# Decoder layer on one core: weight conversion inside turn 0, masks copied into the score banks, sums over keys with stationary probabilities

## What was changed

- The conversion of the QKV weights moves into turn 0 of the pipeline, in three parts, and the loads of these weights are issued by ScalarE's queue; the words for two unpack batches are loaded ahead.
- The unpack turns are 0, 1, 2, 3, 15 and 16 (before 0, 1, 2, 15, 16 and 17). A batch's codes are made at the start of VectorE's turn; the scaling of the down rows goes from VectorE to ScalarE.
- Of eight mask matmuls a turn, six become ScalarE copies of the mask into the score bank, and the score matmuls add to it.
- The sums over keys take the probabilities as the stationary operand and v with a column of ones as the moving one, head by head. The denominators' matmuls, two ScalarE copies and five transposes go.
- The statistics of the third layer norm are made in the turns, one pass each. Several steps of a turn change place on every engine.

```diff
         FIRST, LAST = 4, NB - 1
-        BATCH_TURNS = (0, 1, 2, NB - 1, NB, NB + 1)
...
+
+
+        def weight_cols(u):
...
+            return u % KD, slice(u // KD * D, (u // KD + 1) * D)
+
+        def pe_weights(pe, part):
+
+            pe.wait_ge(loaded[("wq", "wk", "wv")[part]], 16)
+            for u in range(KD * part, KD * (part + 1)):
+                if u >= 4:
+                    pe.wait_ge(*w_dve.after(0, f"w{u - 4}"))
...
+                k, cols = weight_cols(u)
+                act.wait_ge(*w_pe.after(0, f"w{u}"))
+                nc.scalar.mul(w_high[:, k, cols], banks[4 + u % 4][:], W_UNIT).then_inc(w_act.sem, 1)
...
+            for u in range(KD * part, KD * (part + 1)):
+                k, cols = weight_cols(u)
+                dve.wait_ge(*w_act.after(0, f"w{u}"))
+                nc.vector.scalar_tensor_tensor(w_low[:, k, cols], banks[4 + u % 4][:], W_UNIT, w_high[:, k, cols],
+                                               ALU.mult, ALU.subtract).then_inc(w_dve.sem, 1)
...
                 s = score[j % 2][:].rearrange("p (h k) -> p h k", h=4)
-                nc.tensor.matmul(s, ident16, bc(mask_qk, 1, 4), start=True, stop=False, skip_group_check=True)
+                if j < 2:
+                    nc.tensor.matmul(s, ident16, bc(mask_qk, 1, 4), start=True, stop=False, skip_group_check=True)
                 for i in range(4):
                     last = nc.tensor.matmul(s[:, i, :], q_stack[0:3 * HD, 4 * j + i, :], k_stack[0:3 * HD, 4 * j + i, :],
                                             start=False, stop=(i == 3), skip_group_check=True)
...
                 s = score[j % 2][:].rearrange("p (h q) -> p h q", h=4)
-                nc.tensor.matmul(s, ident16, bc(mask_kq, 1, 4), start=True, stop=False, skip_group_check=True)
                 for i in range(4):
                     last = nc.tensor.matmul(s[:, i, :], k_stack[:, 4 * j + i, :], q_stack[:, 4 * j + i, :],
                                             start=False, stop=(i == 3), skip_group_check=True)
+                last.then_inc(a2_pe.sem, 1)
+            def self_sums(r, bank):
+
+                for i in range(8):
+                    h = 8 * r + i
+                    last = nc.tensor.matmul(bank[:, (HD + 1) * i:(HD + 1) * (i + 1)], prob[:, h // 4, h % 4, :], v[:, h, :],
+                                            start=True, stop=True)
                 last.then_inc(a2_pe.sem, 1)
...
+            if first(t):
+                pe_weights(pe, 0)
...
+            if first(t):
+                pe_weights(pe, 1)
...
+                if first(t):
+                    pe.wait_ge(*w_dve.after(0, "w3"))
             project(0, q0, (0,))
...
+            if first(t):
+                pe_weights(pe, 2)
+            if exists(a):
+                pe.wait_ge(*a2_dve.after(a, "qs1"))
+                pe.wait_ge(*a2_act.after(a, "ks1"))
+                pe.wait_ge(*a2_act.after(a, "seed2"))
+                self_scores(2)
...
+            if exists(a):
+                pe.wait_ge(*a2_act.after(a, "seed3"))
+                self_scores(3)
...
+            if exists(a):
+                pe.wait_ge(*a2_act.after(a, "seed_t2"))
+                self_scores_t(2)
+                pe.wait_ge(*a2_act.after(a, "seed_t3"))
+                self_scores_t(3)
+                pe.wait_ge(*a2_act.after(a, "e1"))
                 pe.wait_ge(*last_user((a1_dve, a + 1, "bk"), (a2_dve, a - 1, "att")))
-                for j in range(4):
-                    for i in range(4):
-                        last = nc.tensor.matmul(q1[HD * i:HD * (i + 1), j * P:(j + 1) * P], v[:, 4 * j + i, :],
-                                                prob[:, j, i, :], start=True, stop=True, tile_position=(0, HD * i))
-                last.then_inc(a2_pe.sem, 1)
+                self_sums(0, q1)
+            if exists(c):
+                pe.wait_ge(*a3_dve.after(c, "m2"))
+                cross_scores(3)
+            if exists(a):
                 pe.wait_ge(*a2_act.after(a, "e3"))
                 pe.wait_ge(*(unpacked(t, "down") if batch(t) is not None else a2_act.after(a, "max")))
-                for j in range(4):
-                    for i in range(4):
-                        last = nc.tensor.matmul(t0[HD * i:HD * (i + 1), 0:P], ones_a[:, j, :],
-                                                prob[:, j, i, :], start=(j == 0), stop=(j == 3), tile_position=(0, HD * i))
-                last.then_inc(a2_pe.sem, 1)
-            if exists(c):
-                pe.wait_ge(*a3_dve.after(c, "m2"))
-                cross_scores(3)
-            if exists(a):
-                pe.wait_ge(*a2_act.after(a, "o"))
-                for j in range(4):
-                    last = nc.tensor.transpose(q1[:, j * P:(j + 1) * P], o_t[:, j, :], ident)
-                last.then_inc(a2_pe.sem, 1)
+                self_sums(1, t0)
...
-            if exists(a):
-                pe.wait_ge(*a2_act.after(a, "den"))
-                nc.tensor.transpose(t0[:, 0:P], den_t[:], ident).then_inc(a2_pe.sem, 1)
+            if has_tile(t, 1):
+                gate_up_transposes(1)
...
+        def dve_mean(dve, b, mv, var):
+
+            dve.wait_ge(*f_dve.after(b, "stats"))
+            dve.wait_ge(*n_dve.after(b - 1, "z"))
+            dve.nop(nofuse=True)
+            nc.vector.bn_aggr(mv[:], stf[:, b, :]).then_inc(n_dve.sem, 1)
+            dve.wait_ge(*n_dve.after(b, "mean_var"))
+            nc.vector.tensor_scalar_add(var[:], mv[:, 1:2], LN_EPS).then_inc(n_dve.sem, 1)
...
             if batch(t) is not None:
-                unpack(0)
+                dve.wait_ge(*i_words(batch(t)))
+                dve.wait_ge(*u1_pe.after(batch(t) - 1, "gu"))
+                dve.wait_ge(*u1_act.after(batch(t) - 1, "rows"))
+                codes(dve, batch(t), magnitude, sign, u_dve)
+            if first(t):
+                dve.wait_ge(loaded["x_first"], 16)
+                dve_stats(dve, 0, ln_dve, st1, mv1, var1)
+                dve_scale(dve, 0, ln_dve, ln_pool, z1[:], mv1, rstd1)
+                dve_weights(dve, 0)
...
+            if exists(t - 4):
+                dve.wait_ge(*a4_pool.after(t - 4, "x"))
+                nc.vector.bn_stats(stf[:, t - 4, :], x_all[:, t - 4, :]).then_inc(f_dve.sem, 1)
...
             if exists(a):
-                dve.wait_ge(*a2_pe.after(a, "db"))
...
+                dve.wait_ge(*a2_pe.after(a, "pv0"))
+                dve.wait_ge(*a2_pe.after(a, "pv1"))
...
+                halves = [bank[:, 0:8 * (HD + 1)].rearrange("p (h d) -> p h d", h=8) for bank in (q1, t0)]
+                for r in (1, 0):
+                    last = nc.vector.reciprocal(inv1[:, 8 * r:8 * (r + 1)], halves[r][:, :, HD])
+                last.then_inc(a2_dve.sem, 1)
                 dve.wait_ge(*a2_dve.after(a, "inv"))
...
+                for r in (1, 0):
+                    nc.vector.tensor_tensor(att1[:, 8 * r:8 * (r + 1), :], halves[r][:, :, 0:HD],
+                                            bc(inv1[:, 8 * r:8 * (r + 1)], 2, HD), ALU.mult).then_inc(a2_dve.sem, 1)
...
+            def seed(j, mask):
+
+                nc.scalar.copy(score[j % 2][:].rearrange("p (h k) -> p h k", h=4), bc(mask, 1, 4)).then_inc(a2_act.sem, 1)
+
...
+            if has_tile(t, 0):
+                act.wait_ge(*u_dve.after(batch(t), "code3"))
+                act.wait_ge(*u0_pe.after(batch(t) - 1, "down"))
+                down_rows(dn_rows, 0, first_tile(batch(t)) + 0).then_inc(u0_act.sem, 1)
+            if has_tile(t, 1):
+                act.wait_ge(*u_dve.after(batch(t), "code3"))
+                act.wait_ge(*u1_pe.after(batch(t) - 1, "down"))
+                down_rows(dn_rows, 1, first_tile(batch(t)) + 1).then_inc(u1_act.sem, 1)
...
+            if exists(a):
+                act.wait_ge(*a2_dve.after(a, "m0"))
+                seed(2, mask_qk)
...
+                act.wait_ge(*a2_dve.after(a, "m1"))
+                seed(3, mask_qk)
...
+            if exists(a):
+                act.wait_ge(*a2_dve.after(a, "m2"))
+                seed(0, mask_kq)
+                act.wait_ge(*a2_dve.after(a, "m3"))
+                seed(1, mask_kq)
...
+                act.wait_ge(*a2_act.after(a, "e0"))
+                seed(2, mask_kq)
+                act.wait_ge(*a2_act.after(a, "e1"))
+                seed(3, mask_kq)
...
-            if exists(a):
-                act.wait_ge(*a2_pe.after(a - 1, "ob"))
-                act.wait_ge(*a2_pe.after(a, "pv"))
-                nc.scalar.copy(o_t[:].rearrange("p j q -> p (j q)"), q1[:]).then_inc(a2_act.sem, 1)
-                act.wait_ge(*a2_pe.after(a - 1, "db"))
-                act.wait_ge(*a2_pe.after(a, "den"))
-                nc.scalar.copy(den_t[:], t0[:, 0:P]).then_inc(a2_act.sem, 1)
```

More of the change, by code:

```diff
@@ L97, with __init__ @@
     AHEAD = 3
-    def __init__(self, sem, names, ahead=AHEAD, unit=1):
+    def __init__(self, sem, names, ahead=AHEAD, unit=1, first=0):
         self.sem = sem
@@ L103, in __init__ @@
         self.unit = unit
+        self.first = first
```

(159 more changed lines are left out.)

329 lines of the change are left out of this document (166 added, 163 removed).

## The computation

```python
x = x + _L0_attn_ref(_layernorm(x), Wqkv_w, Wqkv_b)        # 16 heads of 32, rotary, causal
x = x + _L0_xattn_ref(_layernorm(x), ctx_512, ctx_512)     # 32 query heads, 8 key/value heads of 16
x = x + _L0_ffn_ref(_layernorm(x), gate_up_packed, gate_up_scales, down_packed, down_scales)  # hidden 1408

# _L0_attn_ref, after the rotary embedding
scores = jnp.einsum('bthd,bshd->bhts', q, k * scale)
scores = scores + causal_mask                              # triu(-10000, 1)
attn = jax.nn.softmax(scores, axis=-1)
out = jnp.einsum('bhts,bshd->bthd', attn, v)

# _L0_ffn_ref
gate, up = (gate_up[..., :I], gate_up[..., I:])
y = jnp.einsum('bsi,hi->bsh', jax.nn.silu(gate) * up, w_down)
return y / jnp.sqrt(jnp.mean(y * y, axis=-1, keepdims=True) + EPS)
```

## Baseline

| what | us |
|---|---|
| median of three runs (lowest, highest) | 810.04 (809.83, 815.39) |
| the profiled execution, its span | 812.14, 809.7 |
| busy in the span: TensorE | 721.3 (89%) |
| busy: VectorE, ScalarE, GpSimd | 576.7, 438.0, 368.8 |
| mean granted TensorE clock | 0.957 of full speed |
| mean of a ScalarE exponential, 128x512 (L855) | 0.596 |
| mean of a ScalarE copy, 128x128, of the denominators (L943) | 0.266 |
| idle time of VectorE from 150 to 300 us before L695 (the maxima), ended by TensorE L387 | 11.1 |

### Its profile

How to read it: one execution, slowest core, us unless ns; L and a number is a source line. 1 busy time by engine, 2 the same in 40 slices (tenths; PEclk the granted TensorE clock), 3 DMA queues, 4 the chain that set the end, 5 groups by cost and what they waited for, 6 DMA issues and landing times. The chain is left out here.

```text
span 809.7 us, 16403 instructions
## 1 busy us (share of the span) xinstructions
PE 721.3 (89%) x5774; PEld 411.8 (51%) x5774; DVE 576.7 (71%) x977; ACT 438.0 (54%) x695; POOL 368.8 (46%) x389
## 2 busy tenths in 40 slices
PE   4587999999999999999896564988999989999997
PEld 3255555555655555555463331323555545555575
DVE  4698977788877878777888863766865776655631
ACT  3144666666566666566564623676445654554441
POOL 0224334443434444344432311799655656566551
PEclk9799999999999999999997766999999999999999
DMA  8600000000000000000000000000000000000111
GB/s 279 211 9 3 12 2 2 1 0 1 1 0 1 0 1 1 0 1 1 2 11 5 4 1 0 2 0 1 0 1 1 1 0 18 36 0 1 40 57 61
DMA packets 17336, 15.53 MB, mean 19 GB/s; under 512 B 10751, under 2 KB 11018, under 8 KB 17294
## 3 DMA queue, kind: packets, MB, share of 16 engines
q1 hardware_dynamic: 17294, 14.98, 5.9%
HBM read 10.59 MB, written 4.19 MB: 18 GB/s over the span
## 5 line engine op out<-in xcount | busy, mean ns | idle before, releaser
L1231 DVE SCALAR_TENSOR_TENSOR gate<-bank,s_gu,gate 128x512 f32<-128x512 f32 x132 | 99.0, 750 | 83.4 <-PE bank L1193 68.7
L1192 PE MATMUL bank<-w_high,v_gu 128*128 128x512 f16 x352 | 136.5, 388 | 11.1 <-DVE w_low L654 4.4
L1193 PE MATMUL bank<-w_low,v_gu 128*128 128x512 f16 x352 | 134.4, 382 | 0.0
L703 DVE TENSOR_REDUCE xneg_max<-bank 128x8 f32<-128x1024 f32 x64 | 78.3, 1224 | 13.2 <-PE bank L416 12.5
L860 ACT ACTIVATE xprob<-bank 128x1024 f32<-128x1024 f32 x64 | 65.6, 1026 | 34.1 <-PE bank L423 34.1
L1192 PEld LDWEIGHTS bank<-w_high,v_gu 128*128 128x128 f16 x352 | 34.4, 98 | 92.1 <-DVE gate L1231 25.0
L1349 POOL TENSOR_TENSOR up_last<-up,up_last 128x512 f32<-128x512 f32 x44 | 56.7, 1289 | 52.5 <-ACT up_last L1269 52.5
L1269 ACT ACTIVATE up_last<-bank,s_gu 128x512 f32<-128x512 f32 x44 | 30.4, 690 | 91.4 <-PE bank L1193 91.4
L1157 PE MATMUL bank<-wd_high,h_high 128*128 128x512 f32 x132 | 75.6, 573 | 2.7 <-DVE gate L1231 2.7
L659 POOL TENSOR_TENSOR rstd<-var,neg_half 128x1 f32<-128x1 f32 x40 | 23.5, 588 | 118.5 <-DVE var L621 118.5
L371 PE MATMUL bank<-w_high,z_high 128*128 128x512 f16 x192 | 75.2, 392 | 1.5 <-DVE z_low L744 1.5
(11 more groups left out here) (149 smaller groups left out, 1625.9 us busy)
## 6 DMA issues: line engine op xcount, KB each, us to landing
out<-ctx_all SPq DMA_DIRECT2D x16, 256.0 KB, 2.0
x_all<-in_x SPq DMA_DIRECT2D x1, 3584.0 KB, 21.1
raw_w<-in_L_attn_Wqkv_w SPq DMA_DIRECT2D x3, 1024.0 KB, 8.7
bias<-in_L_attn_Wqkv_b SPq DMA_DIRECT2D x1, 768.0 KB, 12.7
words<-in_L_ffn_gate_up_packed SPq DMA_DIRECT2D x11, 64.0 KB, 2.1
x_all<-in_x SPq DMA_DIRECT2D x1, 512.0 KB, 11.7
xq_stack<-xmax_rows SPq DMA_DIRECT2D x32, 4.0 KB, 1.7
words<-in_L_ffn_down_packed SPq DMA_DIRECT2D x11, 32.0 KB, 2.2
```

Source lines behind the costliest of these rows:

```text
L703: nc.vector.tensor_reduce(xneg_max[:].rearrange("p (u h) -> p u h", u=2)[:, :, XG * j:XG * (j + 1)], x01[:].rearrange("p (u g k) -> p u g ...
L1192: nc.tensor.matmul(unit_bank(n, m)[:], values, z_high[:, n % 2, g, :], start=True, stop=False)
L1193: nc.tensor.matmul(unit_bank(n, m)[:], values, z_low[:, n % 2, g, :], start=False, stop=True).then_inc(t_pe.sem, 1)
L1231: nc.vector.scalar_tensor_tensor(acc[:, slot, :], unit_bank(n, m)[:], s_gu[:, w * IT:(w + 1) * IT, :][:, it, g:g + 1], acc[:, slot, :], AL ...
```

## Measured

Slower: a run takes 2.6% more time than it did.

| | median, us | lowest to highest |
|---|---|---|
| before | 809.93 | 808.51 to 815.39 |
| after | 831.54 | 828.64 to 835.61 |

The ratio is 1.0264, 95% interval 1.0202 to 1.0326: slower, where 782 us had been forecast. The profiled execution took 829.26 us, its span is 827.2 us.

The account below looks back on a forecast made before the run. TensorE was taken to bound the steady turns. From 810 us, 15 came off for the turns, 9 for the front and 5 for the drain, with 1 added for turn 3: near 782 us, range 764 to 802.

Parts of the forecast that it names:

- What leaves TensorE comes off the end, as long as the other two keep up.: Steady turns: TensorE, busy 148.08 of 150 us, sets the time; net 1.0 us a turn, 14 to 16 us over sixteen.
- The extra batch costs 1 us in turn 3, and turns 1 and 2 lose nothing.: Turn 3: the unpack batch moved there from the drain gives 1 us back; no loss was entered for turns 1 and 2.
- The new sums are near neutral, 1.8 to 2.6 us a turn.: Sums over keys: 32 passes of 0.055 to 0.08 us each replace 2.4 us a turn, near nothing gained.
- Six masks off TensorE give 1.3 us a turn, with 0.5 for new stalls.: Each turn: six of eight mask matmuls, 0.21 us each, leave TensorE; 0.5 us is deducted for the maximum-copy-matmul chain.
- The front gives 9 us.: Before the first projection, at 28.67 us: loads and normalisation overlap with the conversion, taking 9 us off.
- The drain gives 5 us.: From 435 to 480 us: one unpack batch leaves, down-row scaling goes to ScalarE, statistics are ready; 5 us off.
- The way to the other side: Slower case: full fp32 loads, 4.2 us a turn, plus 2 us waiting on copies; about 825 us, chance of slower 0.06.

## Review

### Why the prediction was wrong

The main cause: all of the change that is neither sums nor masks, above all the new order of steps in a turn and the unpack, loses 32 us by itself. The kernel with only that of the change (old sums, all masks on TensorE) took 842.16 us against 809.91; turns 1 to 4 lost 24.4 us of it and turns 5 to 14 lost 11.1, in the steady turns as idle time of TensorE with the same busy time a turn (24.1 and 24.0 us). The copied masks win 13 us back (829.28 with them). With the new sums as well it is 831.54 us, 2 us more (844.72 against 842.16 with all masks on TensorE), which the runs do not part from nothing; by the traces they cost 8.8 us in turns 5 to 14, and the stretch from turn 15 to the gate/up block gave 5.3 of it back. The new sums cost 37 us in the old order (846.96 us), but in the new one they fill waits that the old sums have (16.3 of 235 us, against 3.1), so the two losses are not added. The conversion in turn 0, the unpack and the order were not taken apart. The steps one by one:

- **"What leaves TensorE comes off the end, as long as the other two keep up."** Wrong, and the step that failed most. VectorE and ScalarE do keep up as totals (about 20.3 and 18.1 us in a turn of 25.7), but the order in which each engine meets the others sets waits that no sum of busy times shows. With the old sums put back into the changed kernel, TensorE stood idle for 1 us a turn in front of them, for the last exponential, and for 0.7 us in front of the cross scores, for a DMA; it was busy 218 of 235 us, and a turn took 24.80 us where its busy time was 23.0. A step that leads to the first wait can be read in the traces, though no kernel put it back alone: three projection matmuls and cross scores, 1.07 us that had stood between the last scores and the sums, now come earlier. The prediction took off 0.5 us a turn for the masks' new place in the chain, put the reordering itself at nothing, and looked at none of its steps.
- **The extra batch costs 1 us in turn 3, and turns 1 and 2 lose nothing.** Wrong by the largest single amount: turns 1 to 4 went from 100.4 to 119.7 us. The batch that came into turn 3 is 8 of the 19 us: with the old list of unpack turns that turn took 25.4 us and not 33.5. Of the other 11 us, 8.4 are in turns 1 and 2, which unpack as before. These four turns, with the batch, stay long with the old sums (120.5 us), with all masks on TensorE (122.7) and with both (124.8). With VectorE's four code steps spread over the turn again they took 115.3 us in the execution that was profiled, and TensorE's wait for the low part of the layer norm (11.0 us) gave way to others; the kernel took 827.37 us, which is no clear gain. Which step makes the rest was not isolated, and stays open.
- **The new sums are near neutral, 1.8 to 2.6 us a turn.** Wrong: the 32 passes take 3.66 us from start to start, 0.114 us each, 1.2 us above the 2.5 us that they replace. The row that gives it had been read: four fp32 loads of 128 columns in 0.42 us, 0.105 us each. The estimate began at 0.055 us, which is the pace of float16 here (0.057). The Trainium skill, "TensorE: Matmul & The Clock Gate", section "LDWEIGHTS (loading the stationary operand)", has the load go by the number of columns, as columns / 1.2 in ns, which is 107 ns for 128; the trace agrees for fp32 (0.105 to 0.116 us). By the Trainium skill, same page, section "Weight-path perf modes — Fast Weight Load (FWL) and DoubleRow", float16 loads of 128 columns are quicker and fp32 ones are not; the trace agrees here too, with eight float16 score products of 128 columns from 203.41 to 203.87 us, 0.057 us each.
- **Nothing was said of the clock behind the sums.** The granted clock fell to 0.50 for some 3 us in many turns, and was 0.93 in the mean of the steady stretch. With six projection matmuls moved between the sums it was 1.00 and a turn took 25.00 us instead of 25.68.
- **Six masks off TensorE give 1.3 us a turn, with 0.5 for new stalls.** The direction and the mean size held: 13 us over sixteen turns, 0.8 us a turn, with the new sums (844.72 to 831.54 us) and with the old (842.16 to 829.28). In the ten steady turns it was 0.61 us a turn with the new sums and 0.96 with the old; the rest came in the turns before and behind them. A copy took 0.587 us, as estimated.
- **The front gives 9 us.** Mis-sized: 5.2 us at the start of turn 1, and the first projection moved by 1.2 us only (28.67 to 27.45). TensorE still waited for the first tokens' layer norm, up to 23.34 us, and 16 transposes of the weights (24.25 to 27.45 us) then stood in front of the projection.
- **The drain gives 5 us.** The stretch from turn 15 to the gate/up block gave 7.1 (111.6 to 104.5 us), but turn 3 paid for it: with the batch back in turn 17 the stretch takes 111.3 us, and the total is 829.39 us. It also took the copied masks: with all masks on TensorE it was 111.0 us though the batch had left it.
- **The way to the other side** was named with its mechanism, loads of 128 columns paid in full beside a short product, at 0.13 us a pass (0.114 measured), and 825 us for the end. Its sum does not come out of its terms: 1.8 us for the sums and 2 us of waits, less 1.3 us for the masks, are 2.5 us a turn and 40 us over sixteen, not 30, so 837 us by its own figures. Its other half, ScalarE's copies making TensorE wait, was not the reason for the rest, as the kernel is 13 us slower without the copies. That its 825 us lies near 831.54 is luck.

### What to carry to other kernels

Price a swap of the stationary and the moving operand by the loads: here each fp32 product of 128 stationary columns cost two loads of 0.105 to 0.116 us, with 33 columns moving. Where several in-order engines hand work to each other, a new order is a change of its own: measure it alone, turn by turn, before any saving of busy time is laid on top of it. Look at what stands between a step and the result of another engine that it needs: 1.07 us of other work moved away from there and up to 1 us of waiting came in its place. A saving of 1.3 us of matmuls was worth 0.8 us here. Moving a batch from the drain into a filling turn cost 8 us there and gave back 7.

### What the runs showed of the hardware

- Here TensorE was busy all the time by the record and still lost its clock. In the changed kernel it showed no gap from 203 to 208 us, 3.66 us of that in products with 33 moving columns, and the granted clock went from 1.00 to 0.50 between 208 and 209 us and back between 211 and 212 us. With three 512-column matmuls in the middle of each half, and the same work otherwise, the mean over 235 us was 1.00, against 0.93.
- A 128x512 copy of a float16 mask by ScalarE into a PSUM bank took 0.587 us, and six of the eight groups of score products then added to what ScalarE had written.
